# Graph network kernel: the attention passes' one-hot matrices move from VectorE to ScalarE, and VectorE's additions wait for an earlier instruction

## The edit

ACT makes the one-hot matrices of the two attention passes, each in two instructions: `apart` takes the square of (destination - column number), and `hot` takes Relu(1 - that), which is 1 where the two are equal and 0 elsewhere. Both write the same buffer of S. `hot(k)` waits for `apart(k)` on its own engine. Three `apart` and two `hot` stand ahead of the loop; in the loop the order on ACT is the mixer's steps of row k, the extra columns of row k, `hot(k+2)`, `apart(k+3)`, and `apart(k+3)` waits until PE has finished row k-1. In these two passes DVE's `onehot` issues nothing. In all seven passes DVE's addition waits for the addition of the row before in place of DVE's last instruction.

```diff
     def pass_act(e, m, steps=None):
         upto = beside(steps)
+        def apart(k):
+            if k < KC:
+                if k >= SRING:
+                    e.wait_ge(*of(m.g, "summed", k - SRING))
+                e.activation(m.S[k % SRING], iotaL, ACT.Square, bias=edl[:, k:k + 1], scale=-1.0).then_inc(
+                    *put("pass_s", m.g, "apart", k))
+        def hot(k):
+            if k < KC:
+                e.wait_ge(*of(m.g, "apart", k))
+                e.activation(m.S[k % SRING], m.S[k % SRING], ACT.Relu, bias=ones[:, 0:1], scale=-1.0).then_inc(
+                    *put("pass_s", m.g, "onehot", k))
+        apart(0)
+        apart(1)
+        hot(0)
+        apart(2)
+        hot(1)
         for k in range(KC):
             upto(k)
             if k >= RING:
                 e.wait_ge(*of(m.g, "summed", k - RING))
             e.activation(m.G[k % RING][:, m.width:m.full], m.extra[:, k, :], ACT.Copy).then_inc(
                 *put("pass_s", m.g, "extra", k))
+            hot(k + 2)
+            apart(k + 3)
     def pass_dve(e, m, steps=None):
...
         def onehot(k):
-            if k < KC:
+            if k < KC and not m.heads:
...
             e.wait_ge(*of(m.g, "summed", k))
-            e.wait_ge(*last("pass_v"))
+            if k:
+                e.wait_ge(*of(m.g, "added", k - 1))
             e.tensor_tensor(o, banks.of(m.g, "added", k)[0:P, 0:m.full], o, ALU.add).then_inc(*put("pass_v", m.g, "added", k))
```

## The program it belongs to

```
alpha = leaky_relu(a_src[src] + a_dst[dst])           # one number for each edge and head
ex    = exp(alpha - segment_max(alpha, dst)[dst])
out   = segment_sum(h[src] * (ex / segment_sum(ex, dst)[dst])[:, :, None], dst)
```

## The kernel as it stood

| | us |
|---|---|
| median of 3 runs | 8009.29 (8005.30 to 8013.14) |
| the profiled execution's own time | 8006.92 |
| its span, first to last instruction | 8005.1 |
| PE busy | 5638.0 (70%) |
| DVE busy | 4350.8 (54%) |
| POOL busy | 4152.6 (52%) |
| ACT busy | 996.9 (12%) |

### Its profile

The page is one execution under the profiler, slowest core; times in us unless marked ns, Lnnn a source line. Parts: engine busy times, 40 slices in busy tenths (PEclk is TensorE's granted clock), DMA queues, the critical chain, the costliest instruction groups (busy, mean ns, idle before and its releaser), DMA issues. The chain is left out here.

```text
span 8005.1 us, 71785 instructions
## 1 busy us (share of the span) xinstructions
PE 5638.0 (70%) x20790; PEld 3418.6 (43%) x20790; DVE 4350.8 (54%) x10812; ACT 996.9 (12%) x2592; POOL 4152.6 (52%) x4069
## 2 busy tenths in 40 slices
PE   4764757737677768847695777386778888884886
PEld 3443433325544333336543444254443224333775
DVE  7565367773255545552245877685643884546111
ACT  1211011111100010011100222120010001001221
POOL 1776737714357647705363666007753774772232
PEclk9996568859888866569855999598889998665998
DMA  1110423325533323316432333203333773333454
GB/s 50 42 42 18 99 85 103 103 51 165 136 102 105 92 69 105 105 42 174 121 80 49 94 94 93 48 15 105 102 86 116 210 210 100 105 105 83 160 162 123
DMA packets 355848, 791.04 MB, mean 99 GB/s; under 512 B 96685, under 2 KB 212667, under 8 KB 341299
## 3 DMA queue, kind: packets, MB, share of 16 engines
q0 software_dynamic: 213504, 491.66, 24.4%
q1 hardware_dynamic: 141963, 294.80, 10.8%
HBM read 708.94 MB, written 77.24 MB: 98 GB/s over the span
## 5 line engine op out<-in xcount | busy, mean ns | idle before, releaser
L2052 PE MATMUL bank<-arena 128*125 128x256 f32 (+3 forms) x5824 | 2551.2, 538 | 919.0 <-DMA arena<-TAB,arena 420.0
L2035 POOL DMA_INDIRECT arena<-TAB,arena x2080 | 1982.2, 953 | 1403.3 <-DMA TAB<-arena 767.0
L2052 PEld LDWEIGHTS bank<-arena 128*125 128x125 f32 x5824 | 1105.1, 229 | 2315.2 <-DVE arena L2075 721.1
L2095 DVE TENSOR_TENSOR arena<-bank,arena 125x256 f32 (+3 forms) x2912 | 1359.8, 467 | 1265.3 <-PE bank L2052 989.4
L2035 POOL DMA_INDIRECT arena<-TABa,arena x832 | 838.7, 1008 | 568.1 <-DVEq L138 250.8
L2075 DVE TENSOR_SCALAR arena<-arena 128x125 f32<-128x125 f32 x2080 | 667.5, 321 | 70.7 <-DMA TAB<-arena 35.1
L1263 POOL DMA_INDIRECT SUM<-arena x192 | 307.8, 1603 | 621.4 <-DVE arena L1484 586.3
L1672 POOL DMA_INDIRECT REC<-arena x400 | 471.0, 1178 | 290.1 <-DVE arena L1890 168.5
L1314 PE MATMUL bank<-arena 128*128 128x256 f32 x2048 | 484.2, 393 | 132.0 <-DVE arena L1472 69.7
L1481 DVE TENSOR_TENSOR arena<-bank,arena 128x512 f32<-128x512 f32 x96 | 66.5, 692 | 923.6 <-PE bank L1328 923.6
L297 PE MATMUL bank<-arena 128*125 128x256 f32 (+4 forms) x1600 | 445.7, 426 | 121.1 <-issue 47.0
(11 more groups left out here) (493 smaller groups left out, 5727.6 us busy)
## 6 DMA issues: line engine op xcount, KB each, us to landing
arena<-L_ffn_pack SPq DMA_DIRECT2D x32, 2054.0 KB, 8.2
arena<-L_ffn_pack SPq DMA_DIRECT2D x64, 1026.0 KB, 5.5
arena<-TAB,arena POOLq DMA_INDIRECT x2080, 2.8
arena<-DLR SPq DMA_DIRECT2D x52, 500.0 KB
arena<-SLR SPq DMA_DIRECT2D x31, 500.0 KB
arena<-TABa,arena POOLq DMA_INDIRECT x832, 2.8
TAB<-arena SPq DMA_DIRECT2D x20, 625.0 KB
arena<-L_ffn_b SPq DMA_DIRECT2D x96, 128.0 KB, 5.5
```

The lines of the kernel that those rows point to most:

```text
L2035: e.indirect_dma_start(out=m.G[k % RING][:, 0:m.width], out_offset=None, in_=m.table[:, :], in_offset=bass.IndirectOffsetOnAxis(ap=eidx[:, ...
L2052: e.matmul(ps[0:P, 0:m.full], m.S[k % SRING], m.G[k % RING], start=True, stop=True).then_inc(*put("pass_p", m.g, "summed", k))
L2095: e.tensor_tensor(o, banks.of(m.g, "added", k)[0:P, 0:m.full], o, ALU.add).then_inc(*put("pass_v", m.g, "added", k))
```

## Expected

DVE was taken to hold POOL above its gather floor in a0 and a2. Gains there (-16, -18, -22, -8, and -1.6 at the beginnings) summed to -66 us: 8009 to 7943 us, range 7908 to 7990.

## On the chip

New time over old: 0.9949, so faster.

The changed kernel takes 7968.42 us (median of 5 runs, 7962.70 to 7970.42); in the same session the kernel before took 8008.28. The ratio is 0.9949, with a 95% interval of 0.9934 to 0.9963: 40 us faster. The forecast was 7943 (range 7908 to 7990, its own narrower range 7918 to 7965).

What follows compares the result with a forecast made beforehand.

Steps and rivals of the forecast that it cites:

- d3a: A pass that gets only the addition's new wait: 0 us, since POOL sets its pace; could give 10 or lose 5.
- a0, without its beginning: Gathers of a0 reach POOL's floor: 18.8 us of room less 3 us for collisions with the mixer, -16 us.
- beginnings of a0 and a2: POOL's first gather ends with DVE's last instruction; 0.82 us of one-hot matrices go in each pass, -1.6 us.
- a2, first stretch: The mixer's keys, 166 rows: 23.8 us of room less bias additions (5 x 0.8) and 2, -18 us.
- a2, seven group stretches: 189 rows of a2's queries fall from 278.90 to 256.6 us, with 20 us of POOL's waiting left, -22 us.
- a2, other 59 rows: The rest of a2's query stretch falls from 87.1 us to 73.9 + 5 at the end, -8 us.
- rival 1: The addition's new wait saves nothing, a DVE row is 0.98 us, half of a2's second-stretch gain goes: 7958 us; chance 0.12.
- rival 3: ACT becomes the bound in a0 and a2 if each new instruction costs above about 0.55 us: 8072 to 8238; chance 0.08.
- Rival 4: a2's room is PE's and not DVE's; only a0 and the beginnings gain: 7992 us; chance 0.07.
- the new waits of `apart`: ACT runs at most two rows ahead; about 3.4 us of delay are free, 20 us of POOL's waiting remain in a2's groups.
- rival 2: ACT's short lead costs more: a2's second stretch gains nothing, the first half of its 18 us: 7982 us; chance 0.13.
- another pass that moves by more than 5 us: Sign of being wrong: a pass other than a0 and a2 changes its time by more than 5 us.

Runs made afterwards that it cites:

- Experiment 4: Eight buffers instead of four for a2's one-hot matrices, against the changed kernel; 7945.71 us, ratio 0.9925 to the kernel before.
- the second profile: The changed kernel run and profiled once more, with nothing changed; 7965.78 us, ratio 0.9956 to the kernel before, a2 578.3 us.
- experiment 11: In passes without heads, the mixer's VectorE steps put behind the row's one-hot matrix, against the changed kernel; 7969.25 us, ratio 0.9961 to the kernel before.
- The move alone: The changed kernel with the addition's old wait, for VectorE's last instruction, in all passes; 7958.16 us, ratio 0.9943 to the kernel before.

## Afterwards

### Why the prediction came out as it did

The direction and the order of size were right, 40 us of the 66 forecast, and the time lay in the range, though 3 us above the forecast's own range of 7918 to 7965. A part of the nearness is luck: the 7.2 us outside the passes, which no term forecast, cover most of d3a's 8.6. Step by step, on the profiled execution:

| term | forecast | measured |
|---|---|---|
| a0, without its beginning | -16 | -12.8 |
| beginnings of a0 and a2 | -1.6 | 0.0 |
| a2, first stretch | -18 | -10.8 |
| a2, seven group stretches | -22 | -8.8 |
| a2, other 59 rows | -8 | -7.5 |
| a2, from the last gather on | 0 | +0.5 |
| d3a | 0 (-10 to +5) | +8.6 |
| the four other passes | 0 | -0.7 |
| outside the passes | 0 | -7.2 |
| sum | -66 | -38.8 |

**Right.** VectorE held POOL back, and leaves the path. In a0 the gathers stand 1.274 us apart on average (1.304 before; 1.259 was the floor): of its 18.8 us of room 6.4 remain, in POOL's waits and lengthened gathers, where 3 were allowed; its end gained 0.4. Weighing to addition is 0.35 us as taken, so rival 1 falls: an addition that waits for an older instruction starts before the weighing ends; with the old wait it starts only at 0.63. The Trainium skill (VectorE: DVE Perf Modes, "The DRAIN you can't avoid"), on which that rival rested, says that the next operation starts only when the pipe is empty and that a semaphore costs nothing extra, but also that a next operation which is not held (by a rule that another section gives) starts earlier; the prediction left the last out. The trace agrees with the last alone: 0.35 us, 0.08 us before the weighing's end, and 0.28 us more where the addition waits for the weighing. `apart` and `hot` take 0.39 us for 0.38, and ACT's busy time in a2's stretches is 149.85 and 240.13 us for 147 and 241. So rival 3 falls: ACT fits by its sum. Rival 4 falls for a2 as a whole, which gained 26.7 us, but not by the sign that the prediction named, query groups near 40 us: a group took 39.8 us before and 38.6 after, on average. Experiment 4 refutes it there: 35.3 us with eight buffers (246.9 for the seven).

**Wrong in size: the new waits of `apart`.** The step held that 3.4 us of delay behind a large multiplication are free and left 20 us of POOL's waiting in the seven group stretches. There the waits above 0.3 us were 32.0 us (24.6 in the second profile), hardly less than the 32.5 of the kernel before. Over the whole of a2 they were 43.1 (33.4). The first stretch had some too, though the prediction had said that waits over 1 us would lie only behind L951: POOL waited 0.6 to 1.4 us at eight places between the keys' rows. With a lead of four or six rows the waits are 7.7 and 8.0 us in the groups and 12.5 and 13.0 in all, and then a2's stretches fall by 16.5 and 38.6 us (eight buffers: 215.1 and 327.4 us), where 18 and 30 were forecast. The forecast priced ACT by its share of the stretch and its lead by one block of PE; it should have asked how fast ACT makes rows when it has to catch up: 1.72 us a row between the squares, against 1.25 of POOL's. That is rival 2's mechanism, at about half of its price.

**Wrong: the beginnings.** The first gather took 7.83 us for 7.84 and in a2 8.03 for 8.04, with no one-hot matrix beside it. So the one-hot matrices were not what held it. The distance of experiment 11 points to L2027, which ended at 1103.74, 0.82 us ahead of the gather's end at 1104.56; it is 0.82 before too (1109.69 and 1110.51), and 0.81 to 0.82 in a0 and a2 of every profile. The one-hot matrices stood behind L2027 and ended with the gather in the earlier trace rows by chance. What it would give to put memset and L2027 elsewhere was not tried.

**Wrong: d3a.** "POOL sets their pace, so 0" forgot that POOL's pace is itself lengthened by VectorE's operations, by their place against its beat. The bound of +5 was too narrow: the rows for it were there, has a gather of 1.75 us in place of 0.95 beside L1050's 1280 columns. The prediction's own sign of being wrong, another pass that moves by more than 5 us, was met.

**What stays open.** The move alone (574.5 in a2) has the short lead too and yet comes out below the change (578 to 589). Its L951 ran at full clock throughout (44.3 us for 52.9 and 48.1), and if that difference is taken off, POOL's waits are 29.0 us there and 34.5 and 29.6 in the change's two profiles. That accounts for most of it by sums alone; why the clock holds in one and not in the other was not tried. The move's profile is also of an execution 13 us below its median, so a part may be chance. A version with six buffers and the wait in a0 and a2 only was not tried either.

### What to carry to other kernels

When work moves to an engine with a queue in order, count how many rows it may run ahead, and compare its pace in the worst stretch (with what else stands in its queue there) with the pace of the row, not its share of the whole stretch; two more buffers were worth some 20 us of the whole here. Try each half of a change alone: here either half gave as much as both. And a wait made shorter in a pass that it can't speed up still moves everything behind it; where VectorE reads two operands from SBUF beside GpSimd's gathers, short operations were the safer ones here.

### What the runs showed of the hardware that was not expected

A gather that starts inside a VectorE operation with two SBUF operands ends 0.81 to 0.83 us after that operation (390 of 395, the others within 0.023 us of its start), and the first gather of a0 and a2 as long after the memset and L2027 (28 of 28); one operation of 1.48 us in two of 0.82 let it in between: d3a 552 to 540 us. The other way round an operation that starts while a gather runs hardly waits: it takes 1.48 to 1.50 us. The wait for the engine's own last instruction, rather than one further back, costs VectorE 0.28 us a row (0.63 to 0.35); taking it away in two passes gave 55 us (8001.23 to 7946.45).
